# The issue order of causal attention on TensorE, VectorE and GpSimd: from fixed pacing to a list scheduled in the source

### What does this kernel compute?

```python
def reference(x, w_qkv, w_out, ...):            # x: (1, 4096, 256) float32
    x = _layernorm(x)                           # xn below
    q, k, v = split_heads(xn @ w_qkv)           # 16 heads of 16
    scores = einsum('bhqd,bhkd->bhqk', q, k) * scale
    scores = where(causal, scores, -inf)
    attn = einsum('bhqk,bhkd->bhqd', softmax(scores), v) @ w_out
    # feed-forward part: the base projection plus one expert of eight, chosen by argmin of a loss
    y = x @ base_W.T + base_b + (relu(x @ Wd + bd) @ Wu + bu) @ Wc.T + bc
    return x_in + attn + y
```

### Which lines change?

The pacing is taken out. When the source is loaded, a class `Plan` runs a model of the attention stage through once: PE, ACT, DVE and POOL have a clock each, and every wait of the kernel is a condition. Whenever PE is free it takes a weighing, a pair of scores or a unit. Weighings go first when too many steps are unweighed, or when they fit into the time before the next feed is needed. Of a pair of scores and a unit, when both could go, the one is taken whose engine (ACT or DVE) runs dry sooner. The order that comes out is the order of the instructions. The two score matmuls of a pair are now issued back to back, behind one wait that asks for both of their banks; units may run ahead by as many items as there are query slots (8). The weighing of a step is one piece, as before. The transposes, reciprocals and normalisations take the place that the model gave them. The amount of work is the same. Cut to its core:

```diff
...
+from collections import deque
...
-LEAD = 4
-LAG = 2
 PROBS = 4
-FIXED = 112
 Q_SLOTS = 8
 Q_LOAD = DMA * 6
 Q_USE = Q_LOAD + DMA * 4
+SCORE_BANKS = 3
+UNIT_SLOTS = 2
+REST_SLOTS = 2
...
-def plan():
...
-    for m, (qc, g) in enumerate(ORDER):
-        units = [(m, kc, t, r) for kc in [*range(qc), None] for t in range(NT) for r in range(2)]
-        first = START[m - 1] - LEAD if m else -LEAD - STEPS[0]
-        last = START[m] - LEAD
-        whole = sum(unit_columns(kc, t) for _, kc, t, _ in units)
-        done = 0
-        for u in units:
-            begin = total(first) + (total(last) - total(first)) * done / whole
-            s = sum(c <= begin for c in columns) - 1
-            (early if s < 0 else at[min(s, last - 1)]).append(u)
-            done += unit_columns(u[1], u[2])
-    for p in range(N_PAIRS // 2, N_PAIRS):
-        n = 2 * p + 3
-        for t in range(NT):
-            at[START[n] + t if n < N_ITEMS else N_STEPS].append((None, p, t, None))
-    return early, at
-EARLY, AT = plan()
-UNITS = EARLY + [u for units in AT for u in units]
-LAST_UNIT = {m: max(k for k, u in enumerate(UNITS) if u[0] == m) for m in range(N_ITEMS)}
-OUT_UNIT = {(u[1], u[2]): k for k, u in enumerate(UNITS) if u[0] is None}
+class Weights:
+    notice = 90
+    score_latency = 175
+    score_column = 0.417
+    row = 7
+    mask = 300
+    weigh_switch = 100
+    weigh_start = 130
+    exp_start, exp_column, exp_least = 100, 0.85, 220
...
+class Plan:
...
+    def run(self):
+        W, NEVER = Weights, 1e18
+        steps = [(n, pos) for n in range(N_ITEMS) for pos in range(STEPS[n])]
+        width = [CH - first_query(n, pos) for n, pos in steps]
+        passes = deque((m, kc, t, r) for m, (qc, _) in enumerate(ORDER)
+                       for kc in [*range(qc), None] for t in range(NT) for r in range(2))
...
+            if projections and max(projections[0][0], rested.get(projections[0][1][1], NEVER)) <= now:
+                u = projections[0][1]
+                unit_at = max(now, at(read, len(made) - UNIT_SLOTS), rested.get(u[1], NEVER))
+            elif passes:
+                u = passes[0]
+                unit_at = max(now, at(read, len(made) - UNIT_SLOTS), queries.get(u[0], NEVER))
+            elif projections:
+                u = projections[0][1]
+                unit_at = max(now, projections[0][0], at(read, len(made) - UNIT_SLOTS), rested.get(u[1], NEVER))
+            score_at = NEVER
+            if pair < 2 * N_STEPS:
+                score_at = max(now, at(exped, 2 * pair + 1 - SCORE_BANKS), rows.get(steps[pair // 2][0], NEVER))
+            weigh_at, piece, whole = NEVER, 0.0, 0
+            if step < N_STEPS and step < pair // 2:
+                n, pos = steps[step]
+                weigh_at = max(now, selected.get(step, NEVER) if pos < NT else at(exped, step * J + J - 1))
+                if pos == 0 and n:
+                    weigh_at = max(weigh_at, taken.get(n - 1, NEVER))
+                whole = width[step]
+                pieces = 1
+                piece = W.weigh_switch * in_row_tiles + W.weigh_start + 4 * W.score_column * whole / pieces
+            act_dry, dve_dry = free["act"], free["dve"]
+            for e in range(len(exped), len(scored)):
+                act_dry = max(act_dry, scored[e] + W.notice) + exp_time(e // J)
+            for k in range(len(read), len(made)):
+                dve_dry = max(dve_dry, made[k] + W.notice) + read_time(self.units[k])
+            if score_at <= now and unit_at <= now:
+                score_first = act_dry <= dve_dry
+            else:
+                score_first = score_at <= unit_at
+            feed_at = score_at if score_first else unit_at
+            behind = pair // 2 - step
+            weigh = weigh_at < NEVER and (
+                behind >= PROBS or (weigh_at <= feed_at and behind >= PROBS - 1) or
+                (weigh_at < feed_at and weigh_at + piece <= max(act_dry - W.spare if score_at < NEVER else 0, feed_at)))
+            work = []
+            if weigh:
+                work.append((weigh_at, 0, "weigh", None))
+            elif feed_at < NEVER:
+                work.append((feed_at, 0, "score" if score_first else "unit", None))
+            if len(exped) < len(scored):
+                e = len(exped)
+                begin = max(free["act"], scored[e] + W.notice, at(weighed, e // J - PROBS))
+                if begin < NEVER:
+                    work.append((begin, 1, "exp", None))
+            own = []
+            if len(read) < len(made):
+                own.append((max(free["dve"], made[len(read)] + W.notice), 1, "read", None))
+            for ready, urgent, kind, n in duties:
+                if kind == "take" and n:
+                    ready = max(ready, normalised.get(n - 1, NEVER))
+                elif kind == "invert" and n % 2 == 0 and n:
+                    ready = max(ready, put.get(n // 2 - 1, NEVER))
+                elif kind == "put" and n >= NCH + 2:
+                    last = (None, n - 2, NT - 1, None)
+                    ready = max(ready, made[self.units.index(last)] if last in self.units[:len(made)] else NEVER)
+                if ready < NEVER:
+                    own.append((max(free["dve"], ready), urgent, kind, n))
+            if own:
+                begin, _, kind, n = min(own)
+                work.append((begin, 2, kind, n))
+            if not work:
+                break
+            begin, engine, kind, n = min(work, key=lambda w: w[:2])
+            if kind == "score":
+                in_row_tiles = True
+                scored += [begin + W.score_column * width[pair // 2] + W.score_latency] * 2
+                free["pe"] = begin + max(W.row + W.score_column * width[pair // 2], 60)
+                pair += 1
+                m = steps[(pair - 1) // 2][0] + Q_SLOTS
+                if pair == 2 * START[m - Q_SLOTS + 1] and m < N_ITEMS:
+                    queries[m] = begin + W.queries
+                    self.queries_at.setdefault(max(len(read) - 1, 0), []).append(m)
+            elif kind == "unit":
+                in_row_tiles = True
+                self.before[pair].append(None)
+                self.units.append(u)
+                if u[0] is None:
+                    projections.popleft()
+                    length = W.project
+                else:
+                    passes.popleft()
+                    length = max(W.row + W.score_column * columns(u) / 2, 60) + (W.mask if u[1] is None else 0)
+                free["pe"] = begin + length
+                made.append(begin + length + W.score_latency)
+            elif kind == "weigh":
+                in_row_tiles = False
+                first = CH - whole + part * whole // pieces
+                part += 1
+                self.before[pair].append((step, first, first + whole // pieces))
+                free["pe"] = begin + piece
+                if part == pieces:
+                    part = 0
+                    weighed.append(begin + piece + W.score_latency)
+                    n, pos = steps[step]
+                    if pos == STEPS[n] - 1:
+                        duties.append((weighed[-1] + W.notice, 0, "take", n))
+                    step += 1
+            elif kind == "exp":
+                e = len(exped)
+                free["act"] = begin + exp_time(e // J)
+                exped.append(free["act"])
+                if steps[e // J][1] < NT and e % J == J - 1:
+                    free["pool"] = max(free["pool"], free["act"] + W.notice) + W.select
+                    selected[e // J] = free["pool"] + W.notice
+            elif kind == "read":
+                u = self.units[len(read)]
+                free["dve"] = begin + read_time(u)
+                read.append(free["dve"])
+                if u[0] is None and u[2] == NT - 1 and u[1] + REST_SLOTS < N_PAIRS:
+                    rested[u[1] + REST_SLOTS] = free["dve"] + W.rest
+                    self.rest_at.setdefault(len(read) + 3, []).append(u[1] + REST_SLOTS)
+                to_read[u[0]] -= 1
+                if u[0] is not None and to_read[u[0]] == 0:
+                    duties.append((0.0, 0, "split", u[0]))
+            else:
+                ready, urgent = next(d[:2] for d in duties if d[2:] == (kind, n))
+                duties.remove((ready, urgent, kind, n))
+                if kind == "split":
+                    free["dve"] = begin + W.split
+                    rows[n] = free["dve"] + W.rows
...
+PLAN = Plan()
+UNITS = PLAN.units
...
+            for k, u in enumerate(UNITS):
+                for m in PLAN.queries_at.get(k, ()):
+                    sp.wait_ge(s2_ready, START[m - Q_SLOTS + 1] * J)
...
-            def unit(k, u):
-                if u[0] is None:
-                    project(k, u[1], u[2])
-                else:
-                    maxima(k, *u)
-            def score(n, pos, j):
+            def scores(n, pos, r):
                 qc, g = ORDER[n]
                 kc, i, q0 = step_at(n, pos)
```

(236 more changed lines are left out.)

19 lines of the change are left out of this document (3 added, 16 removed).

### Where does the old version spend its time?

One profiled execution on the slowest core, in us unless ns is written; L12 is line 12 of the kernel. 1 busy time (PEld: TensorE's weight loads), 2 busy tenths in 40 slices (PEclk: granted clock), 3 DMA queues, 4 the chain that ended last, 5 costly groups with the idle time before them and its releaser, 6 DMA issues.

```text
span 1756.5 us, 27783 instructions
## 1 busy us (share of the span) xinstructions
PE 1606.3 (91%) x10418; PEld 481.1 (27%) x10418; DVE 1423.9 (81%) x1733; ACT 1180.9 (67%) x2448; POOL 101.7 (6%) x165
## 2 busy tenths in 40 slices
PE   5899788898988988999999999999999999999998
PEld 3556322121222222221222222222222222222223
DVE  6433778888998989999999998889789788787673
ACT  4430146575776767877788787877787777777674
POOL 0000011000000000000000000000000000000111
PEclk9999658897999999999999999999999999999999
DMA  4896100000000000000000000000000000000001
GB/s 133 185 211 154 49 10 10 6 6 5 6 6 1 6 5 1 6 5 1 6 1 6 1 5 6 1 5 1 18 18 1 18 18 9 22 6 25 14 16 46
DMA packets 50831, 46.13 MB, mean 26 GB/s; under 512 B 8454, under 2 KB 50312, under 8 KB 50696
## 3 DMA queue, kind: packets, MB, share of 16 engines
q1 hardware_dynamic: 49466, 43.22, 9.7%
q10 hardware_dynamic: 1234, 1.13, 0.2%
HBM read 27.28 MB, written 16.78 MB: 25 GB/s over the span
## 4 chain that ended last, share of the span: by engine, by line
PE 62%; DVE 22%; issue 3%; ACT 3%; POOL 0%; POOLq 0%; ACTq 0%
PE acc L762 25%; PE s L748 20%; DVE maxes L850 18%; PE s L720 12%; PE s L724 3%; ACT probs L814 3%; PE s L733 2%; DVE mrows L880 1%; DVE o_t L886 1%; DVE on L899 1%; DVE negmax L871 0%; DVE mparts L874 0%; DVE mparts L873 0%; DVE l_rec L890 0%; POOL probs L832 0%
## 5 line engine op out<-in xcount | busy, mean ns | idle before, releaser
L814 ACT ACTIVATE probs<-s 128x512 f32<-128x512 f32 (+3 forms) x2304 | 1124.9, 566 | 432.4 <-PE s L748 430.2
L850 DVE TENSOR_REDUCE maxes<-s 128x2 f32<-128x1024 f32 (+3 forms) x1152 | 1251.4, 1127 | 189.1 <-PE s L724 88.4
L748 PE MATMUL s<-q_st,k_st 50*128 50x512 f16 (+3 forms) x2304 | 651.3, 377 | 30.3 <-ACT probs L814 16.3
L762 PE MATMUL acc<-probs,v_sb 128*17 128x512 f32 (+3 forms) x4608 | 580.3, 582 | 0.0
L720 PE MATMUL s<-k_st,q_st 48*128 48x512 f16 (+3 forms) x2304 | 453.2, 377 | 83.6 <-DVE maxes L850 77.2
L748 PEld LDWEIGHTS s<-q_st,k_st 50*128 50x128 f16 x2304 | 168.4, 94 | 684.0 <-ACT probs L814 544.9
L720 PEld LDWEIGHTS s<-k_st,q_st 48*128 48x128 f16 x2304 | 135.7, 95 | 256.7 <-issue 243.5
L832 POOL TENSOR_SCALAR_AFFINE_SELECT probs<-probs 128x512 f32<-128x512 f32 x128 | 81.6, 637 | 1641.6 <-ACT probs L814 1641.2
L762 PEld LDWEIGHTS acc<-probs,v_sb 128*17 128x17 f32 x4608 | 80.8, 96 | 163.4 <-issue 128.7
L724 PE MATMUL s<-mask,ident_b 128*128 128x128 bf16 x512 | 77.3, 236 | 0.0
L558 PE MATMUL qk_ps<-xnT,wqkv 128*128 128x512 f32 x128 | 62.5, 642 | 7.4 <-DVE stage L495 7.4
(11 more groups left out here) (80 smaller groups left out, 311.3 us busy)
## 6 DMA issues: line engine op xcount, KB each, us to landing
x_sb<-in_x SPq DMA_DIRECT2D x16, 512.0 KB, 4.6
qk_parts<-stage SPq DMA_DIRECT2D x32, 256.0 KB, 2.9
k_st<-qk_parts SPq DMA_DIRECT2D x48, 128.0 KB, 5.1
q_st<-qk_parts SPq DMA_DIRECT2D x192, 32.0 KB
rest_scratch<-x_sb SPq DMA_DIRECT2D x8, 512.0 KB, 3.0
rest<-rest_scratch SPq DMA_DIRECT2D x8, 512.0 KB, 4.0
out<-rest SPq DMA_DIRECT2D x32, 128.0 KB, 1.7
q_st<-mrows SPq DMA_DIRECT2D x128, 2.0 KB
```

Source lines behind the costliest of these rows:

```text
L748: mm(s2[:, e % 3, q0:CH], k_at(SM, j % 2, 2 * g + j // 2, kc * CH + i * P, P), q_at(SM, j % 2, n, j // 2, q0, CH - q0), start=True, stop=T ...
L762: last = mm(acc[32 * j:32 * j + VW, q0:CH], v_sb[:, kc * NT + i, g * J + j, :], probs[:, mu % PROBS, j, q0:CH], start=(pos == 0), stop=(po ...
L814: nc.scalar.activation(probs[:, mu % PROBS, j, q0:CH], s2[:, e % 3, q0:CH], ACT.Exp, scale=scale).then_inc(exp_done, 1)
L850: v.tensor_reduce(out=dst, in_=s1[:, slot:slot + 2, 0:n], axis=AX.X, op=ALU.max).then_inc(s1_read, 1)
```

### How fast was the old version?

| | |
|---|---|
| median of three runs | 1751.99 us |
| profiled execution, its own time | 1758.19 us |
| span of the profile | 1756.5 us |
| mean granted clock of TensorE | 0.955 of full speed |
| TensorE (PE) matmuls busy | 1606.3 us, 91% |
| VectorE (DVE) busy | 1423.9 us, 81% |
| ScalarE (ACT) busy | 1180.9 us, 67% |
| GpSimd (POOL) busy | 101.7 us, 6% |
| chain that ended last | PE 62%, DVE 22%, issue 3%, ACT 3% |

### Faster or slower?

The kernel now needs 4.3% more time.

The changed kernel takes 1827.89 us (median of four runs, 1822.87 to 1832.33) against 1752.7 us for the kernel before on the same chip: the ratio is 1.0428, 95% interval 1.0399 to 1.0458. It was forecast at 1651 us, 101 us faster than before; it came out 75 us slower.

The account below looks back on a forecast made before the run. VectorE was taken as nearest its limit: 1330 us of work at a 9% idle share gives 1455 us, with the start 1641 us, plus 10 us for the last items 1651 us; range 1590 to 1715 us in 8 of 10 cases.

Parts of the forecast that it names:

- VectorE can be kept as full late as in its best stretch: Attention stage: units running up to eight items ahead hold VectorE's idle share at 9%, as from 500 to 800 us.
- Up to 198 us of TensorE's record time are freed: Scores on TensorE: run side by side in pairs, they shrink from 651 us towards the 453 us of the maxima's matmuls.
- ScalarE has room: Exponentials on ScalarE: with 1125 us of work, they would not limit the forecast kernel.
- The way to the other side that the forecast named: Pairs needing two of three banks starve ScalarE, 0.87 us in each of 576 steps, ending near 1820 us; slower: chance 0.09.

### Why the forecast of a faster kernel was wrong

In what follows an item is a chunk of 512 queries with four heads; its maxima are found first, in units of two matmuls and one reduction on VectorE, and put beside its queries by four transfers. Then come its steps, each of four scores on TensorE, four exponentials on ScalarE and one weighing on TensorE. The scores share three banks, and a score can go when the exponential that reads its bank is done. A gap is the time from the last exponential of an item to the first of the next.

**The main cause: two waits that stop TensorE's single queue.** The kernel went from 1752.7 us to 1827.9 us; it was forecast at 1651 us. First, on SyncE's queue the six query loads for an item eight places on were put ahead of the four small transfers that release the next item's scores. With these loads issued behind the transfers, the order of the compute engines unchanged, the kernel took 1786.3 us: 41.6 of the 75 us. Second, the two scores of a pair wait together for both of their banks. With a wait for each score alone it took 1796.6 us: 31.3 us (known to about 10), and TensorE's wait for exponentials ahead of its scores fell from 96.7 to 20.9 us. With both edits it took 1767.8 us, so that the two explain 60 of 75 us. Both make TensorE stand, and with it what is queued behind, though neither adds work.

**The step that failed: "VectorE can be kept as full late as in its best stretch".** The forecast brought VectorE's idle share down to the 9% of its best stretch, from 240 to 125 us of idle time, and so won its whole 101 us. (The busy time was set at 1330 us and is 1342 by the trace, which moves the sum by 13 us only.) Its idle time ahead of the maxima went up instead, from 189.1 to 208.4 us. Running up to eight items ahead was allowed, but the list didn't do it: at the first exponential of a late item, only 3 or 8 units were done beyond what this item needs, about as many as before (6 or 7). The rule feeds whichever of ScalarE and VectorE runs dry sooner, so both go forward together; that this alone kept the lead small is read from the source and was not tried. In the growing items it was less than before: 1 to 4 units instead of 7 or more. The ten items from 18 to 27 took 509 us instead of 513. In full steps one period is 2.45 us long in the changed kernel, for example from the weighing at 1000.89 us to that at 1003.34:

```profile
998.99 7.21 DVE L1002 TENSOR_REDUCE maxes<-s 128x2 f32<-128x1024 f32 x6
...
1000.89 1.05 PE L928 MATMUL acc<-probs,v_sb 128*17 128x512 f32 x8
...
1002.36 2.16 ACT L967 ACTIVATE probs<-s 128x512 f32<-128x512 f32 x4 [0.29 <-PE s L911]
...
1003.34 1.05 PE L928 MATMUL acc<-probs,v_sb 128*17 128x512 f32 x8
```

Four exponentials take 2.16 of it, and two reductions of 1.2 us fill it on VectorE. The kernel before had the same period, 2.44 us, in its best steps (weighings at 1000.38 and 1002.82 us), so there was little to win there. Late items need two units a step or fewer, and since no larger lead was built up, VectorE idled there in both kernels (239 us busy of 300 before, 246 after, from 1400 to 1700 us). The error of the sum was to carry one stretch's idle share over to stretches with another limit.

**"Up to 198 us of TensorE's record time are freed": right in size, and no gain in time came of it.** The scores' union (the time in which at least one of them runs) fell from 651 to 451 us, and TensorE's busy time from 1606 to 1555 us. But its idle time ahead of the scores rose from 30 to 155 us. With the pairs alone put into the order before, the kernel took 1794.5 us, 42 more, and with a wait for each score besides 1779.1 us, still 26 more. In the changed kernel a wait for each score raised the scores' union again to 580 us and made the kernel 31 us faster: here the time at which a bank comes round again counted for more than the overlap of two matmuls. The Trainium skill warns that matmul busy time is a bad measure of how close a kernel is to its limit, because matmuls are pipelined ("Trainium Kernel Development and Optimization", Performance Expectations). The traces agree: 91% fell to 85% in a kernel that takes 75 us more.

**"ScalarE has room": wrong.** It had idle time, but its feed is a loop through TensorE: a score waits for an exponential, and an exponential for a score. With the joined wait, the third exponential of most steps starts 0.58 us after the second, where it was 0.48 us. The union of the exponentials went from 1125 to 1165 us, and back to 1122 us when the scores waited singly.

**The way to the other side that the forecast named: the place was right, the mechanism partly, the sum wrong.** It priced the pair's wait with a weighing in between at 0.87 us in each of 576 steps, 501 us of ScalarE's idle time against 432, and a kernel near 1820 us. That the measured time lies close to this is chance. ScalarE idled 461 us, the joined wait was worth 31 us, and the larger part came from a queue that the forecast hadn't looked at. The diff showed it: the loads stood in the same loop, ahead of the maxima's transfers.

**The missing term: the lead of the maxima.** Before, the maxima of an item were ready about 9 us or more before its first exponential, so a late transfer cost nothing, and nothing waited for it. After, in items 2 to 17 they are ready 4.3 or 7.7 us before it (once 8.9), the bare time of the transfers without and with the loads in front, and ScalarE stands empty for 6 or 12 us between the growing items. With the old lead put into the new list, nothing waited for the transfers and the gaps fell from 149 to 17 us, but the time only to 1805.0 us: ScalarE's idle time inside items 2 to 17 rose from 179 to 274 us instead. VectorE works through most of a 12 us gap (it is idle for 2.1 of the 12.6 us ahead of item 14), so that a gap is not lost as a whole. That the lead matters more as a cover for the transfers than for the gap itself is a reading of these numbers and was not tried apart.

**What stays open.** 15 us (0.7%) remain with both waits mended. In that run items 2 to 17 took 962 us against 937 before and items 18 to 27 took 505 against 513. Three things differ there from the kernel before, and none was tried alone. The gaps are still 121 us against 18. The two scores of a pair still stand back to back, which cost 26 us in the old order. And TensorE is at half clock for 248 us against 159, with 53 slow weighings (over 1.3 us) against 24; but with extra matmuls in its stretches without scores it was at half clock for 269 us instead of the changed kernel's 289, and the kernel took 1840.1 us, so that the clock's share is not shown.

### What carries over to other kernels?

When an order is laid down by a model, give the model every queue, the one that only issues DMAs too, and put what releases a waiting engine ahead of what is needed much later. A wait should cover only what the next instruction needs: joining two costs the earlier one its head start and stops whatever stands behind on that queue. Ask for each "freed" engine time whether that engine's occupation or a loop of waits sets the period in the steady steps, and read the period itself from the timeline (here 2.44 to 2.45 us in both kernels) before giving a gain to it.

### What did the runs show of the hardware?

SyncE's issue of transfers is itself a cost on a chain: six query loads of 32 KB took 2.64 us and four transfers of 2 KB 2.69 us to issue, and the first of the scores could go about 1.1 us after the last was issued (983.72 to 984.82 us). From 980.00 to 985.40 us TensorE worked 0.97 of 5.40 us, its granted clock from there to 990.00 us was 0.50 (1.2 GHz), and a weighing that usually takes 1.05 us took 1.91 us there. The fall isn't tied to so idle a stretch alone: from 885 to 890 us the granted clock was 0.56, though TensorE had been busy for 4.41 of the 5 us before. The row of the slow weighing in the changed kernel's timeline:

```profile
989.05 1.91 PE L928 MATMUL acc<-probs,v_sb 128*17 128x512 f32 x8
```
